# Attention scores from two float32r parts in four row groups of TensorE, and value products in two halves of 256 queries

### Which function is being tuned?

```python
# x: 8 batches x 512 tokens x 128 features, 16 heads of 8
def _L0_attn_ref(x, wq, bq, wk, bk, wv, bv, wo, bo):
    q = jnp.einsum('bsd,hde->bhse', x, wq) + bq
    k = jnp.einsum('bsd,hde->bhse', x, wk) + bk
    v = jnp.einsum('bsd,hde->bhse', x, wv) + bv
    scale = 1.0 / jnp.sqrt(jnp.asarray(q.shape[-1], q.dtype))
    scores = jax.nn.softmax(jnp.einsum('bhse,bhte->bhst', q, k) * scale, axis=-1)
    att = jnp.einsum('bhst,bhte->bhse', scores, v)
    b, h, s, e = att.shape
    att = att.transpose(0, 2, 1, 3).reshape(b, s, h * e)
    return att @ wo.T + bo
...
h = _layernorm(x, axis=-1) * (1 + ca) + sa
x = x + ga * _L0_attn_ref(h, ...)
h = _layernorm(x, axis=-1) * (1 + cb) + sb
x = x + gb * _L0_ffn_ref(h, ...)
# ... then layer 1 in the same frame, with other functions
```

### What does the change do?

Queries and keys are cut into two float32r parts (high and low) instead of three bfloat16 parts. A score is three products of parts (high x high, high x low, low x high), so a head's stack has 24 rows, and 26 with the two parts of the maximum. The stacks are float32. Four heads lie in the four row groups of 32 partitions, and consecutive score products take different row groups (`head_of_score`). The low part is made by VectorE in one step; GpSimd's two steps for each of queries and keys are gone, and two of its four steps for the maxima. The stacks have buffers of their own, no longer shared with the expert weights; they are loaded by four transfers for each stack, and the first score of a batch waits for all eight. Their constant rows of ones are set by clearing the whole key stack to 1.0 on GpSimd at the start. The value products of four heads are issued as two sets of four matmuls of 256 queries, the first behind unit 1 and the second behind unit 3 of each four, where all eight passes stood behind unit 3. The maxima are transposed in float32.

```diff
-PARTS = 3
-TERMS = PARTS * PARTS
-STACK = TERMS * HD
+PARTS = 2
+K_SLOTS = (0, 0, 1)
+Q_SLOTS = (0, 1, 0)
+SLOTS = len(K_SLOTS)
+STACK = SLOTS * HD
 MROW = STACK
+GROUP = P // HG
...
+def head_of_score(v):
+    return (v + 2) % HG
...
-        even = [weights0[:, i].bitcast(BF16).rearrange("p (h t) -> p h t", h=H) for i in range(2)]
-        q_stack = [even[0], sb("q_stack1", [P, H, T], BF16)[:]]
-        k_stack = [even[1], sb("k_stack1", [P, H, T], BF16)[:]]
+        q_stack = [sb(f"q_stack{i}", [P, NG, T]) for i in range(2)]
+        k_stack = [sb(f"k_stack{i}", [P, NG, T]) for i in range(2)]
...
-            def load_stacks(j, par):
-                n = HG * T
-                sp.dma_start(k_stack[par][0:STACK, HG * j:HG * (j + 1), :],
-                             window(scratch["k"], n * j, [[H * T, PARTS * HD], [0, PARTS], [1, n]])
-                             ).then_inc(stack_in[j], 16)
-                sp.dma_start(q_stack[par][0:STACK, HG * j:HG * (j + 1), :],
-                             window(scratch["q"], n * j, [[H * T, PARTS * HD], [HD * H * T, PARTS], [1, n]])
-                             ).then_inc(stack_in[j], 16)
+            def load_stacks(stack, dram, par):
+                for g in range(HG):
+                    sp.dma_start(stack[par][GROUP * g:GROUP * g + STACK, :, :],
+                                 window(dram, T * g, [[H * T, STACK], [HG * T, NG], [1, T]])).then_inc(stack_in, 16)
...
+                nc.gpsimd.memset(k_stack[i][:], 1.0).then_inc(consts, 1)
...
-            def split(rest, rest_ready, parts, second, third, saved, slots, bb):
...
-                nc.gpsimd.tensor_copy(parts[:, 1, :], rest[:]).then_inc(second, 1)
-                pool.wait_ge(second, bb + 1)
-                nc.gpsimd.tensor_tensor(parts[:, 2, :], rest[:], parts[:, 1, :], ALU.subtract).then_inc(third, 1)
...
-                n = (v % HG) * NT + v // HG
+                n = head_of_score(v) * NT + v // HG
...
-                    nc.vector.scalar_tensor_tensor(rst[:], bank[:], bias[:], parts[:, 0, :], ALU.add, ALU.subtract
-                                                   ).then_inc(ready, 1)
+                    nc.vector.scalar_tensor_tensor(parts[:, 1, :], bank[:], bias[:], parts[:, 0, :].bitcast(F32),
+                                                   ALU.add, ALU.subtract).then_inc(second, 1)
...
             def score(bs, js, v, u, par):
-                if v == 0:
-                    pe.wait_ge(stack_in[js], 32 * (bs + 1))
+                if js == 0 and v == 0:
+                    pe.wait_ge(stack_in, 16 * 2 * HG * (bs + 1))
...
-                h, t = HG * js + v % HG, v // HG
-                nc.tensor.matmul(ps_s[u % SBANKS][:], q_stack[par][0:STACK, h, quarter(t)], k_stack[par][0:STACK, h, :],
-                                 start=True, stop=True).then_inc(s_filled, 1)
+                first, t = GROUP * head_of_score(v), v // HG
+                rows_ = slice(first, first + STACK)
+                nc.tensor.matmul(ps_s[u % SBANKS][:], q_stack[par][rows_, js, quarter(t)].bitcast(F32R),
+                                 k_stack[par][rows_, js, :].bitcast(F32R), start=True, stop=True).then_inc(s_filled, 1)
...
-                h = HG * j + g
-                nc.tensor.matmul(ps_t[u % TBANKS][:], k_stack[par][0:STACK + PARTS, h, quarter(t)],
-                                 q_stack[par][0:STACK + PARTS, h, :], start=True, stop=True).then_inc(t_filled, 1)
-
-            def weigh(b, k, par):
+                rows_ = slice(GROUP * g, GROUP * g + STACK + PARTS)
+                nc.tensor.matmul(ps_t[u % TBANKS][:], k_stack[par][rows_, j, quarter(t)].bitcast(F32R),
+                                 q_stack[par][rows_, j, :].bitcast(F32R), start=True, stop=True).then_inc(t_filled, 1)
+
+            def weigh(b, k, par, i):
...
-                if t == 0:
+                if t == 0 and i == 0:
                     pe.wait_ge(av_saved, NG * b + j)
+                some = slice(T // 2 * i, T // 2 * (i + 1))
                 for g in range(HG):
-                    last = nc.tensor.matmul(ps_av[32 * g:32 * (g + 1), :], v_ext[par][:, t, HG * j + g, :],
-                                            probs[:, (HG * k + g) % RING, :], start=(t == 0), stop=(t == NT - 1))
-                last.then_inc(av_done, 1)
+                    last = nc.tensor.matmul(ps_av[32 * g:32 * (g + 1), some], v_ext[par][:, t, HG * j + g, :],
+                                            probs[:, (HG * k + g) % RING, some], start=(t == 0 and i == 0),
+                                            stop=(t == NT - 1), skip_group_check=True)
+                if i:
+                    last.then_inc(av_done, 1)
...
-                    if u == HG - 1 and it.before:
-                        weigh(prev, H - 1, 1 - par)
-                    elif u % HG == HG - 1 and u >= HG and it.here:
-                        weigh(b, u // HG - 1, par)
+                    if u % HG in (1, 3):
+                        if u < HG and it.before:
+                            weigh(prev, H - 1, 1 - par, u % HG // 2)
+                        elif u >= HG and it.here:
+                            weigh(b, u // HG - 1, par, u % HG // 2)
```

More of the change, by code:

```diff
@@ L45 @@
 SBANKS, TBANKS = 3, 2
-QSLOTS = 5
 PAD = 1e6
@@ L185, in program_attention @@
         rstd2 = sb("rstd2", [P, 3, NT])
[L186 to L189, removed]
+        q_parts = sb("q_parts", [P, PARTS, T], F32R)
+        k_parts = sb("k_parts", [P, PARTS, T], F32R)
         nmax = sb("nmax", [P, NG, HG * NT])
-        m_rest = sb("m_rest", [P, HG * NT])
-        m_parts = sb("m_parts", [P, NG, PARTS * HG * NT], BF16)
-        m_rows = sb("m_rows", [PARTS * HG * NT, NG, P], BF16)
+        m_parts = sb("m_parts", [P, NG, PARTS * HG * NT], F32R)
+        m_rows = sb("m_rows", [PARTS * HG * NT, NG, P])
         att = sb("att", [P, 2, T])
@@ L260, in program_attention @@
         k_saved = sem("k_saved")
-        stack_in = [sem(f"stack_in{j}") for j in range(NG)]
+        stack_in = sem("stack_in")
         s_filled = sem("s_filled")
@@ L342, in _ @@
             sp.dma_start(x_all[:, 1:B], io["x"][1:B].rearrange("b (t p) d -> p b t d", p=P)).then_inc(x_in, 16)
-            sp.wait_ge(consts, 1)
-            for i in range(2):
-                sp.dma_start(k_stack[i][MROW:MROW + PARTS], ones[:]).then_inc(ones_in, 16)
             def move_maxima(bb, j, par):
                 sp.wait_ge(m_rows_ready[j], bb + 1)
-                sp.dma_start(q_stack[par][MROW:MROW + PARTS, HG * j:HG * (j + 1), :],
-                             m_rows[:, j, :]).then_inc(m_in[j], 16)
+                for c in range(PARTS):
+                    sp.dma_start(q_stack[par][MROW + c:P:GROUP, j, :],
+                                 m_rows[HG * NT * c:HG * NT * (c + 1), j, :]).then_inc(m_in[j], 16)
@@ L353, in save_parts @@
             def save_parts(parts, ready, saved, dram, slots, bb):
-                for j in range(NG):
-                    sp.wait_ge(stack_in[j], 32 * bb)
-                    settle(sp)
+                sp.wait_ge(stack_in, 16 * 2 * HG * bb)
+                settle(sp)
                 for c in range(PARTS):
                     sp.wait_ge(ready[c], bb + 1)
-                    for slot in range(c, slots, PARTS):
-                        sp.dma_start(dram.ap()[slot * HD:(slot + 1) * HD].rearrange("e h t -> h e t"),
-                                     parts[:, c, :]).then_inc(saved, 16)
@@ L364, in load_stacks @@
-            def load_stacks(j, par):
-                n = HG * T
-                sp.dma_start(k_stack[par][0:STACK, HG * j:HG * (j + 1), :],
-                             window(scratch["k"], n * j, [[H * T, PARTS * HD], [0, PARTS], [1, n]])
-                             ).then_inc(stack_in[j], 16)
-                sp.dma_start(q_stack[par][0:STACK, HG * j:HG * (j + 1), :],
-                             window(scratch["q"], n * j, [[H * T, PARTS * HD], [HD * H * T, PARTS], [1, n]])
-                             ).then_inc(stack_in[j], 16)
+                    for slot, part in enumerate(slots):
+                        if part == c:
+                            sp.dma_start(dram.ap()[slot * HD:(slot + 1) * HD].rearrange("e h t -> h e t"),
+                                         parts[:, c, :].bitcast(F32)).then_inc(saved, 16)
@@ L393, in iteration @@
                         settle(sp)
-                    sp.wait_ge(k_saved, 16 * PARTS * (nxt + 1))
+                    if not it.here:
+                        sp.wait_ge(consts, 3)
+                    sp.wait_ge(k_saved, 16 * SLOTS * (nxt + 1))
                     settle(sp)
-                    sp.wait_ge(q_saved, 16 * QSLOTS * (nxt + 1))
+                    load_stacks(k_stack, scratch["k"], 1 - par)
+                    sp.wait_ge(q_saved, 16 * SLOTS * (nxt + 1))
                     settle(sp)
-                    load_stacks(0, 1 - par)
-                    load_stacks(1, 1 - par)
+                    load_stacks(q_stack, scratch["q"], 1 - par)
```

(40 more changed lines are left out.)

52 lines of the change are left out of this document (14 added, 38 removed).

### What does the profiler show before the change?

How to read it: one execution, slowest core, us unless ns; L and a number is a source line. 1 busy time by engine, 2 the same in 40 slices (tenths; PEclk the granted TensorE clock), 3 DMA queues, 4 the chain that set the end, 5 groups by cost and what they waited for, 6 DMA issues and landing times.

```text
span 1172.3 us, 21238 instructions
## 1 busy us (share of the span) xinstructions
PE 982.9 (84%) x6249; PEld 617.1 (53%) x6249; DVE 765.9 (65%) x1912; ACT 579.5 (49%) x1225; POOL 444.6 (38%) x625
## 2 busy tenths in 40 slices
PE   4699999999899999994198999999996539999763
PEld 3123333333233333322197888889885439999621
DVE  3668787878687878897178756665665335656333
ACT  1047676767576767772023533542453116666421
POOL 4030313131222222121324565665544326666532
PEclk9569999999899999996599999999998559999876
DMA  5433333232232424510700000100101012222232
GB/s 135 145 113 82 124 80 126 80 125 80 96 108 94 110 93 112 183 52 10 277 19 19 20 29 28 31 26 21 34 8 48 18 32 67 66 66 69 75 96 79
DMA packets 55645, 90.11 MB, mean 77 GB/s; under 512 B 9393, under 2 KB 40539, under 8 KB 54902
## 3 DMA queue, kind: packets, MB, share of 16 engines
q1 hardware_dynamic: 45942, 58.68, 17.5%
q0 software_dynamic: 9600, 30.24, 7.3%
HBM read 49.62 MB, written 39.30 MB: 76 GB/s over the span
## 4 chain that ended last, share of the span: by engine, by line
PE 34%; DVE 6%; issue 3%; DMA 3%; POOL 3%; ACT 3%; SPq 0%; DVEq 0%; ACTq 0%; POOLq 0%
PE a L2030 6%; PE tb L1860 5%; PE a L1852 4%; PE a L1870 4%; PE b_ L2039 3%; PE c L1826 2%; PE a L2039 2%; PE b_ L1826 2%; DMA weights<-back_dram 1%; DMA xg<-tokens_dram,row_of 1%; PE b_ L1922 1%; PE b_ L1821 1%; ACT L1418 1%; PE b_ L1914 1%; POOL rows_dram L1303 1%
## 5 line engine op out<-in xcount | busy, mean ns | idle before, releaser
L630 DVE TENSOR_REDUCE nmax<-ps_s 128x1 f32<-128x512 f32 x512 | 324.6, 682 | 87.3 <-PE ps_s L795 86.1
L524 ACT ACTIVATE p_ring<-ps_t 128x512 f32<-128x512 f32 x512 | 287.1, 597 | 141.1 <-PE ps_t L806 137.6
L817 PE MATMUL ps_av<-p_ring,v_ext 128*32 128x512 f32 x1024 | 138.8, 615 | 0.0
L795 PE MATMUL ps_s<-weights 72*128 72x512 bf16 x256 | 108.3, 427 | 18.8 <-DMA weights<-q_parts_dram 15.3
L1466 ACT ACTIVATE weights<-a,wtile 128x128 f32<-128x128 f32 x288 | 82.3, 368 | 49.6 <-PE a L2030 49.6
L1330 POOL DMA_INDIRECT back_dram<-weights,target x72 | 84.0, 1167 | 57.9 <-DVE weights L1783 52.0
L806 PE MATMUL ps_t<-weights 75*128 75x512 bf16 x256 | 102.0, 399 | 2.8 <-ACT p_ring L524 1.7
L806 PE MATMUL ps_t<-q_stack,k_stack 75*128 75x512 bf16 x256 | 96.7, 382 | 3.9 <-ACT p_ring L524 2.0
L795 PE MATMUL ps_s<-k_stack,q_stack 72*128 72x512 bf16 x256 | 98.1, 383 | 1.3 <-DVE nmax L630 1.3
L1374 ACT ACTIVATE hid<-a 128x512 f32<-128x512 f32 x64 | 38.2, 597 | 112.9 <-PE a L1852 112.7
L1303 POOL DMA_INDIRECT rows_dram<-hrow,slot x64 | 63.2, 987 | 64.3 <-DVE slot L1690 45.9
(11 more groups left out here) (286 smaller groups left out, 1682.7 us busy)
## 6 DMA issues: line engine op xcount, KB each, us to landing
rows_dram<-wmod POOLq DMA_DIRECT2D x8, 2145.0 KB, 7.8
q_parts_dram<-q_parts SPq DMA_DIRECT2D x40, 128.0 KB, 2.4
xt<-rows_dram SPq DMA_DIRECT2D x72, 65.0 KB, 1.9
weights<-k_parts_dram SPq DMA_DIRECT2D x16, 288.0 KB
weights<-q_parts_dram SPq DMA_DIRECT2D x16, 288.0 KB
k_stack<-k_parts_dram SPq DMA_DIRECT2D x16, 288.0 KB
q_stack<-q_parts_dram SPq DMA_DIRECT2D x16, 288.0 KB
wall<-in_wall SPq DMA_DIRECT2D x1, 4112.0 KB, 20.8
```

The source lines that it names most:

```text
L524: nc.scalar.activation(probs[:, u % RING, :], ps_t[u % TBANKS][:], ACT.Exp, scale=HD ** -0.5).then_inc(exp_done, 1)
L630: nc.vector.tensor_reduce(nmax[:, js, n:n + 1], ps_s[u % SBANKS][:], AX.X, ALU.max, negate=True).then_inc(max_done, 1)
L795: nc.tensor.matmul(ps_s[u % SBANKS][:], q_stack[par][0:STACK, h, quarter(t)], k_stack[par][0:STACK, h, :], start=True, stop=True).then_inc ...
L817: last = nc.tensor.matmul(ps_av[32 * g:32 * (g + 1), :], v_ext[par][:, t, HG * j + g, :], probs[:, (HG * k + g) % RING, :], start=(t == 0) ...
```

### What were the times without the change?

| | before |
|---|---|
| time, median of 3 runs | 1172.29 us (1171.61 to 1173.83) |
| the profiled execution, its own time | 1173.97 us |
| span of the trace | 1172.3 us |
| PE busy | 982.9 us (84%), 6249 matmuls |
| DVE busy | 765.9 us (65%) |
| ACT busy | 579.5 us (49%) |
| POOL busy | 444.6 us (38%) |
| mean granted clock of TensorE | 0.901 |

### What happened to the run time?

New time over old: 1.071, so slower.

The changed kernel is slower: 1293.49 us as the median of ten runs, against 1171.9 us for the kernel before. The changed kernel's runs spread from 1249 to 1312 us. The ratio is 1.071 (95% interval 1.066 to 1.076); it compares only the quickest of them, and of the medians it is 1.104. The profiled execution took 1285.35 us.

A forecast was written before the change was run, and what follows sets the result against it. TensorE was taken to bound the attention before the change, DVE after it. Seven iterations saving 47 us in all and a start about 5 us earlier gave 1172 - 52 = 1120 us, range 1085 to 1172.

The forecast's parts named there:

- TensorE sets the pace before the change: In an attention iteration of 58.7 us at full clock, PE is busy 56.8 us, DVE 47.8 and ACT 41.3.
- A float32r product of 512 columns costs what the bfloat16 one does: Score products: taken to cost the same in either type, with bfloat16 starts 0.22 us apart; no row showed it.
- Neighbours in different row groups overlap by half: Score products, 28 us of an iteration: PE falls by about 14 us to 43, leaving DVE longest at 47.8.
- Splitting the value products mostly closes DVE's gap: In each group of four units, no 1.07 us piece holds PE, so DVE's 0.70 us gap mostly closes.
- The start comes 5 us earlier, with a little lost to the larger memset: First score, at 40.06 us before, comes about 5 us earlier without GpSimd's splitting, less a little for the memset.
- An iteration takes 52 us: Attention iteration: DVE's 47.8 us plus some 4 us of in-order waits, 6.7 us less; seven iterations give 47 us.
- The way to the other side, 1200 us: PE at 1.2 GHz a third of the time costs about 11 us per iteration, ending near 1200; slower given 0.14.

### Why was the prediction wrong, point by point?

The main cause of the outcome: the change cuts the rows of TensorE at work in a score product from 72 and 75 to 24 and 26, and with so few rows at work TensorE doesn't hold its full clock of 2.4 GHz. From 75 to 550 us the mean granted clock is 0.65, against 0.99 before (75 to 500 us), so about 70% of that stretch runs at 1.2 GHz ((1 - 0.65) / 0.5). That the score products' rows do it is seen in a run of the kernel before in which only the rows were cut: with its bfloat16 score products over 8 and 11 rows instead of 72 and 75, and the same instructions, columns, layout and order, it took 1507 us instead of 1175, and its score products 0.60 to 0.63 us instead of 0.38. Cutting rows this way also makes the scores nearly zero and the probabilities nearly uniform. The same is seen with queries and keys of full size in two runs that read the changed kernel's stacks as bfloat16, with no overlap: 24 and 26 rows gave a clock of 0.56 and 1518 us, 24 and 128 rows 0.86 and 1337 us. So neither small values nor the layout can be the whole of it: the first trial keeps the layout of the kernel before, and the second has no small values. What the runs don't tell apart is the number of rows and the number of row groups of 32 partitions that a product takes: 72 and 75 rows lie in three, 8 to 26 rows in one.

Nothing shows that gaps or the overlap lower the clock. PE is busy for 96% of the stretch, against 97% before. The kernels whose products overlap, and so have several row groups at work at once, had the higher clock of each pair: 0.76 against 0.56 with bfloat16, 0.65 against 0.53 with float32r.

The type has a share too. The changed kernel with its stacks read as bfloat16 took 1217 us at a clock of 0.76, against 1293 us at 0.65; over 24 and 128 rows the clock was 0.86 in bfloat16 and 0.61 in float32r. The bfloat16 readings also step over every second element, which was not tried apart. How the two shares add up, and why a float32r product holds the clock less, stays open.

Now the steps of the prediction.

- TensorE sets the pace before the change, with 56.8 us busy in an iteration of 58.7 us. Right as a reading of the bottleneck: what slowed PE came out in the time.
- A float32r product of 512 columns costs what the bfloat16 one does. No row backed it, but it is right at full clock: with all of them in one row group they start 0.23 us apart, against 0.22 us for bfloat16 before.
- Neighbours in different row groups overlap by half. Right in direction and undersized: in the changed kernel two neighbours start 0.01 us apart. With all scores in one row group, and so without overlap, the changed kernel took 1575 us instead of 1293. The Trainium skill, "TensorE: Matmul & The Clock Gate", in "Why this matters for your kernels", states that matmuls of few rows placed in distinct row groups run concurrently, with starts within 4 ns of each other; the trace agrees, with 0.01 us at its resolution.
- Splitting the value products mostly closes DVE's gap. Right for the gap in the changed kernel (0.24 us instead of 0.70 at full clock), but the split has a price that the sum left out: two halves hold PE for 1.14 us, the whole for 1.00 (its record says 1.07, but the next product starts 1.00 us behind it). The split alone, in the kernel before, made it slower: 1196 us, ratio 1.022 (1.017 to 1.027).
- The start comes 5 us earlier, with a little lost to the larger memset. Right in size (the first score runs at 34.42 us instead of 40.06), but by two parts that the prediction didn't have: the last part of the queries is ready 11.2 us earlier, and the longer wait for the transfers, all eight of which the first score needs now, gives 5.5 us of that back. So the size is partly luck. The memset costs next to nothing (the first batch's hT, its normalised tokens, starts at 13.2 us instead of 13.1).
- An iteration takes 52 us. This is the step that failed: it measured 72 to 78 us. At full clock a group of four units does take 2.71 us instead of 3.18; 16 groups would save 7.5 us, where 6.7 were forecast. So the sum fits the work, as far as one group shows; but it was made with the clock of the kernel before, as if the clock belonged to the kernel and not to what PE is given to do. At half clock the group takes 3.74 us, and what overlaps with nothing grows by up to 1.7 times (four transposes 1.12 us instead of 0.66).
- The way to the other side, 1200 us, was named rightly as the clock, and given too small a chance and too small a size. It took PE to be at 1.2 GHz for a third of the time, because of gaps between its products or a dearer product; it is there for about 70%, and without more gaps: at 328 us, for one, the clock falls while PE counts as busy in each of the three microseconds around, and with all scores in one row group PE is busy 50.00 of 50.00 us at a clock of 0.50.

The balance closes, counted from one batch's hT to another's. The second batch's comes 5.7 us earlier (66.49 against 72.18). The six iterations from there to the eighth batch's take 453.4 us instead of 358.7, which is 94.7 us more. From there to the second program it is 154.2 us instead of 131.3, 22.9 us more. That makes 112 us, by which the second program starts later; the spans differ by 111 us.

The Trainium skill, "TensorE: Matmul & The Clock Gate", in "What's actually happening" (Part 1), says that the throttled state is the default, that activity releases it, and that the monitor sets the clock by "how busy the PE has been recently". By that rule alone the run with all scores in one row group should have kept the full clock from 100 to 150 us, where PE was busy for 50.00 of 50.00 us; it ran at 0.50. The measurement decides: busy time as the profile counts it doesn't by itself keep this clock.

### What carries over to other kernels?

Where TensorE sets the pace at full clock, a change that does the same work with fewer rows of the array must be costed at both clocks, for the full one may not be held. Here the change was worth 15% of a group at full clock, and at half clock its group took 18% longer than the old one at full clock (2.71 and 3.74 us against 3.18). Fewer rows in a product are no saving by themselves, as a product takes as long with 8 rows as with 72 (0.38 us each at full clock); here the saving was only in the overlap, and the products of many rows may be what keeps the clock. After such a change look at the clock and at the duration of one product first, and read waits only when both are as before.

### What did the runs show of the hardware that I had not expected?

- TensorE's clock can stay at 1.2 GHz while PE's record shows no idle time: 50.00 of 50.00 us busy at 0.50, with products of 24 and 26 rows in one row group; and the same, by the record, from 350 to 400 us with bfloat16 products of 8 and 11 rows and plain float32 value products between them.
- The recorded clock can be wrong for hundreds of microseconds: in the run with 8 and 11 rows it said 1.00 from 50 to 300 us, while nearly every transposed score product took 0.63 us, where 0.38 is full speed. Three more executions of the same kernel, as long within 1%, have a mean clock of 0.67 to 0.68 on record, this one 0.76. The Trainium skill, "TensorE: Matmul & The Clock Gate", in "Seeing it yourself", warns that these trace events have been seen to be unreliable on trn2, and this run agrees. The duration of a known product is the better witness.
- Products that alternate between 24 and 128 rows start 0.72 us apart at half clock, those of one row group 0.43. In bfloat16 at full clock the alternating ones start 0.33 us apart, where the kernel before starts its own 0.22 us apart. Both differences, 0.29 and 0.11 us, are about the length of a weight load (0.28 and 0.10 us).
- At full clock eight passes of 256 columns of float32 in four column groups take 0.57 us, eight of 512 columns 1.00 us: halving the columns doesn't halve the time.
